# Mixing stage of a Perceiver layer: reordering four engines' queues, and expert 7's weights split on VectorE

**Profiler page.** How to read it: one execution, slowest core, us unless ns; L and a number is a source line. 1 busy time by engine, 2 the same in 40 slices (tenths; PEclk the granted TensorE clock), 3 DMA queues, 4 the chain that set the end, 5 groups by cost and what they waited for, 6 DMA issues and landing times.

```text
span 1141.3 us, 27538 instructions
## 1 busy us (share of the span) xinstructions
PE 952.1 (83%) x9069; PEld 717.1 (63%) x9070; DVE 711.0 (62%) x1433; ACT 555.4 (49%) x1186; POOL 738.8 (65%) x1032
## 2 busy tenths in 40 slices
PE   4655899999999999996758897884629999999994
PEld 3344677777777777775334555453428888888883
DVE  6423577777777777775669585955456557553343
ACT  0332466666666666664336463544306454545541
POOL 8489766666666666675237374667669999920495
PEclk9887799999999999998879898887959999999997
DMA  8001133322222232291000000210124555412325
GB/s 298 0 19 52 40 95 91 89 78 85 81 78 78 80 86 78 78 263 42 1 1 1 1 1 1 74 38 5 70 89 133 164 170 156 143 46 62 99 76 168
DMA packets 96411, 91.58 MB, mean 80 GB/s; under 512 B 4593, under 2 KB 89713, under 8 KB 96113
## 3 DMA queue, kind: packets, MB, share of 16 engines
q1 hardware_dynamic: 51824, 46.98, 13.7%
q0 software_dynamic: 7424, 25.17, 6.7%
q10 hardware_dynamic: 37120, 18.88, 6.0%
HBM read 53.79 MB, written 37.22 MB: 80 GB/s over the span
## 4 chain that ended last, share of the span: by engine, by line
PE 62%; POOL 14%; DVE 11%; issue 6%; ACT 5%; DMA 1%; POOLq 0%; DVEq 0%; SPq 0%; ACTq 0%
PE PS L1307 9%; PE PS L803 9%; PE PS L1288 8%; PE PS L1771 6%; PE PS L1800 6%; PE PS L1788 6%; PE PS L1761 5%; PE PS L1815 4%; POOL arena L1088 3%; POOL arena L315 2%; PE PS L901 2%; PE PS L1819 1%; DVE arena L1685 1%; PE PS L820 1%; PE PS L1729 1%
## 5 line engine op out<-in xcount | busy, mean ns | idle before, releaser
L1564 ACT ACTIVATE arena<-PS 128x640 f16<-128x640 f32 x128 | 90.1, 704 | 184.5 <-PE PS L1819 184.5
L803 PE MATMUL PS<-arena 128*128 128x512 f16 (+1 forms) x768 | 150.2, 358 | 16.9 <-POOL arena L315 8.8
L1250 DVE TENSOR_TENSOR arena<-arena 128x1024 f16<-128x1024 f32 x46 | 101.9, 2232 | 95.7 <-ACT arena L1137 95.7
L1666 DVE SCALAR_TENSOR_TENSOR arena<-PS,arena 128x640 f16<-128x640 f32 x128 | 105.4, 824 | 75.0 <-ACT arena L1564 75.0
L1288 PE MATMUL PS<-arena 128*128 x1104 | 124.6, 273 | 10.9 <-issue 10.9
L803 PEld LDWEIGHTS PS<-arena 128*128 128x128 f16 x768 | 78.4, 103 | 83.0 <-POOL arena L315 9.8
L1307 PE MATMUL PS<-arena 128*128 128x256 f16 x1104 | 127.0, 276 | 1.9 <-DVE arena L1204 1.6
L315 POOL TENSOR_TENSOR arena<-arena 128x512 f16<-128x512 f32 (+1 forms) x64 | 85.5, 1353 | 60.2 <-ACT arena L515 28.6
L1288 PEld LDWEIGHTS PS<-arena 128*128 128x128 f16 x1104 | 105.8, 98 | 29.7 <-issue 16.9
L1695 DVE TENSOR_REDUCE arena<-PS 128x2 f32<-128x514 f32 x128 | 88.7, 693 | 55.8 <-PE PS L1788 55.8
L1307 PEld LDWEIGHTS PS<-arena 128*128 x1104 | 106.9, 99 | 18.4 <-issue 4.0
(11 more groups left out here) (237 smaller groups left out, 1836.9 us busy)
## 6 DMA issues: line engine op xcount, KB each, us to landing
routed<-arena ACTq DMA_DIRECT2D x16, 1152.0 KB, 6.1
arena<-in_ctx_t SPq DMA_DIRECT2D x64, 257.0 KB, 2.8
arena<-in_w POOLq DMA_DIRECT2D x16, 1024.0 KB, 6.0
returned<-arena SPq DMA_DIRECT2D x1, 5888.0 KB, 27.3
arena<-routed SPq DMA_DIRECT2D x23, 256.0 KB, 2.8
returned<-arena SPq DMA_DIRECT2D x23, 256.0 KB, 2.2
arena<-in_b SPq DMA_DIRECT2D x23, 128.0 KB, 3.1
arena<-in_w_all SPq DMA_DIRECT2D x1, 2312.0 KB, 12.6
```

The lines of the kernel that those rows point to most:

```text
L803: ins = te.matmul(out, lhs(a), rhs(b), start=n == 0, stop=n == last)
L1250: v.tensor_tensor(hid16[:, par, f, LO], gel[:, f], hid16[:, par, f, HI], ALU.subtract).then_inc(g_lo, 1)
L1666: v.scalar_tensor_tensor(PT[:, LO], PS[:, 6:8].rearrange("p a n -> p (a n)")[:, 0:5 * P], P_SCALE, PT[:, HI], ALU.mult, ALU.subtract).then ...
```

**Old kernel.**

| | before |
|---|---|
| median of 3 runs | 1144.61 us (1143.01 to 1144.63) |
| the profiled execution | 1143.1 us, span 1141.3 us |
| TensorE busy over the span | 952.1 us (83%) |
| GpSimd, VectorE, ScalarE busy | 738.8, 711.0, 555.4 us |

**Reference program.**

```python
# x: (64, 32, 256); a layer of three blocks
x = x + cross_attention(layernorm(x), ctx)              # 16 heads, 257 context rows
x = x + rwkv(layernorm(x))                              # the "mixing stage"
x = x + experts(layernorm(x))                           # 8 experts, top 2

def rwkv(x):                                            # B=64, T=32, C=256, I=1024
    h = rmsnorm(x, ln1_w); sh = shift(h)                # shift: one row later, zero first
    k = mix(h, sh, k) @ W_key; v = mix(h, sh, v) @ W_value
    r = sigmoid(mix(h, sh, r) @ W_recept)
    x = x + r * wkv_scan(k, v, w, u) @ W_out            # time mixing
    h = rmsnorm(x, ln2_w); sh = shift(h)
    k2 = square(relu(mix(h, sh, k2) @ W_key2))          # channel mixing
    r2 = sigmoid(mix(h, sh, r2) @ W_recept2)
    return x + r2 * (k2 @ W_value2)

def experts(x):
    gate = softmax(x @ w_gate.T)                        # top_k(gate, 2) per row
    h = gelu(x @ W1[e] + b1[e]); y = h @ W2[e] + b2[e]
    return sum of the two chosen y, each times its gate
```

**Patch.** In steps 1 to 3 TensorE makes the receptance products (`channel_rows`) one tile at a time between keys 3 to 7, the scores after the keys, and `W_out` ahead of value tile 2. ScalarE takes `rw_high(1)` and the softmax exponent ahead of the next chunk's front rows. VectorE makes the gates ahead of `time_end`. In step 4 the routing of chunk 2 goes first on ScalarE and TensorE, and VectorE splits expert 7's `W1` and `W2` (`split_last`) in the place of GpSimd. GpSimd's scatters move to other places in steps 3 and 4.

```diff
@@ -399,49 +399,61 @@
                 if tm:
                     euv_of(s, 1)
                 if s < NC:
+                    if s == NC - 1:
+                        scatter(0, 0)
                     if cm:
                         k2_lo_of(range(3))
                     if tm:
                         rw_lo_of(0)
                     if cm:
                         k2_lo_of(range(3, FC))
+                        rw_lo_of(1)
                     if nx:
                         first_rs(s + 1)
-                    if s >= 3:
-                        scatter(s - 3, 0)
-                    if tm:
+                    if s == 0:
                         rw_lo_of(1)
-                    if s >= 3:
-                        scatter(s - 3, 1)
+                    if s == NC - 1:
+                        scatter(0, 1)
                     if tm:
                         pool.wait_ge(y_var, s + 1)
                         g.tensor_tensor(rs2, ve2, neghalf[:, 0:CT], ALU.pow).then_inc(y_rs, 1)
                     if nx:
                         euv_of(s + 1, 0)
+                    if s == NC - 1:
+                        third_rs()
                     if tm:
                         pool.wait_ge(h2_t, s + 1)
                         difference(d2T, h2T).then_inc(d2_t, 1)
-                    if cm:
+                    if cm and s < NC - 1:
                         third_rs()
+                    if s == NC - 1:
+                        scatter_tile(1, 0, 0)
+                        scatter_tile(1, 0, 1)
                 elif s == NC:
-                    pool.wait_ge(h2_n, NC)
-                    split_w1(NE - 1)
+                    scatter_tile(1, 0, 2)
+                    scatter_tile(1, 0, 3)
                     for f in range(FC):
                         k2_lo_of([f])
-                        scatter_tile(1, f // CT, f % CT)
+                        if f < CT:
+                            scatter_tile(1, 1, f)
+                        else:
+                            scatter_tile(2, 0, f - CT)
+                        if f == 4:
+                            pool.wait_ge(w1_ready, 1)
+                            load_w1(NE - 2)
+                    pool.wait_ge(w2_ready, 1)
+                    load_w2(NE - 2)
+                    scatter(2, 1)
                     third_rs()
-                    scatter(2, 0)
-                    scatter(2, 1)
                 else:
                     for a in range(NC - 1):
                         pool.wait_ge(routed_sent[a], 2 * CT * 16)
                         pool.sem_inc(chunks_in, 1)
                     scatter(NC - 1, 0)
                     scatter(NC - 1, 1)
-                    pool.wait_ge(back_ready, 1)
-                    split_w2(NE - 1)
                     pool.wait_ge(routed_sent[NC - 1], 2 * CT * 16)
                     pool.sem_inc(chunks_in, 1)
+                    pool.wait_ge(back_ready, 1)
 
             euv_of(0, 0)
             chunk_steps(step)
@@ -532,6 +544,21 @@
                     chunk = gate[:, r * CT:(r + 1) * CT]
                     a.activation(chunk, chunk, ACT.Exp).then_inc(sm_exp, 1)
 
+                def routed_columns():
+                    third_norm()
+                    act.wait_ge(x3_ps, r + 1)
+                    for k in range(KC):
+                        ins = a.activation(x3T[:, k], PS[:, 2 + k], ACT.Copy)
+                    ins.then_inc(x3_out, 1)
+
+                def channel_gates():
+                    for p in range(2):
+                        act.wait_ge(r2_ps, c * 2 + p + 1)
+                        a.activation(r2N[:, 2 * p:2 * p + 2], PS[:, 2 + p].rearrange("p (a n) -> p a n", a=2), ACT.Tanh,
+                                     scale=0.5 / WS).then_inc(r2_out, 1)
+
+                if s == NC:
+                    routed_columns()
                 if cm:
                     for m in range(2):
                         for k in range(KC):
@@ -540,45 +567,44 @@
                 if tm and cm:
                     value_out(s, 1)
                     gate_out(s, 1)
-                if rt:
-                    third_norm()
-                    act.wait_ge(x3_ps, r + 1)
-                    for k in range(KC):
-                        ins = a.activation(x3T[:, k], PS[:, 2 + k], ACT.Copy)
-                    ins.then_inc(x3_out, 1)
+                if rt and s != NC:
+                    routed_columns()
                 if cm:
+                    if s == NC:
+                        scores_out()
                     relu(0)
                     for f in range(1, FC + 1):
                         square(f - 1)
+                        if f == 3 and s == NC:
+                            channel_gates()
                         if f < FC:
                             relu(f)
                         square_hi(f - 1)
-                        if f == 3:
-                            for p in range(2):
-                                act.wait_ge(r2_ps, c * 2 + p + 1)
-                                a.activation(r2N[:, 2 * p:2 * p + 2], PS[:, 2 + p].rearrange("p (a n) -> p a n", a=2), ACT.Tanh,
-                                             scale=0.5 / WS).then_inc(r2_out, 1)
+                        if f == 1 and s == NC:
+                            exponent()
                         if f == 4 and tm:
                             rw_high(0)
-                        if f == 5 and rt:
+                    if s < NC:
+                        channel_gates()
+                        if rt:
                             scores_out()
-                        if f == 7 and s == NC:
-                            exponent()
                 else:
                     if tm:
                         rw_high(0)
                     if rt:
                         scores_out()
                         exponent()
+                if tm and s:
+                    rw_high(1)
+                if rt and s < NC:
+                    exponent()
                 if nx:
                     front_rows(s + 1)
                     front_high(s + 1)
                 if tm and s:
                     first_norm(s)
-                if tm:
+                if s == 0:
                     rw_high(1)
-                if rt and s < NC:
-                    exponent()
                 if tm:
                     act.wait_ge(y_rs, s + 1)
                     for i in range(CT):
@@ -750,10 +776,18 @@
                 rows = tiles_of(s, 0, CT)
                 own.mark(v.tensor_tensor(rows, rows, yN, ALU.add))
 
+            def split_last(f32, loaded, at_col, form, ready, **sizes):
+                dve.wait_ge(loaded, 16)
+                w = experts[:, NE - 1, at_col:at_col + W2_AT].rearrange(form, a=2, **sizes)
+                own.link(v.tensor_scalar(w[:, :, HI], f32, WS, None, ALU.mult))
+                v.scalar_tensor_tensor(w[:, :, LO], f32, WS, w[:, :, HI], ALU.mult, ALU.subtract).then_inc(ready, 1)
+
             def step(s, tm, cm, rt, nx):
                 c, r = s - 1, s - 2
                 if s == 1:
                     wkv_below(s, 0)
+                if s == NC:
+                    places(s - 3)
                 if cm:
                     dve.wait_ge(d2_t, s)
                     need(dve, mix2_lo, c * 4)
@@ -761,7 +795,7 @@
                         for k in range(KC):
                             v.scalar_tensor_tensor(fold((mix2f, top)[m][:, k]), fold(d2T[:, k]), vec[:, col, k:k + 1], h2T[:, k, :, 0:SQ],
                                                    ALU.mult, ALU.add).then_inc(mixed2, 1)
-                if s in (NC - 1, NC):
+                if s == NC - 1:
                     places(s - 3)
                 if tm:
                     if s != 1:
@@ -772,22 +806,23 @@
                 if tm:
                     wkv_below(s, 1)
                     wkv_ratio(s, 1)
+                if rt:
+                    gates_shift(r)
+                    gates(r)
+                if s == NC:
+                    dve.wait_ge(h2_n, NC)
+                    dve.wait_ge(mix2_lo, 4 * NC)
+                    split_last(w1f, w1_in, 0, "p (k a f) -> p k a f", w1_ready, k=KC)
+                    places(r)
+                    split_last(w2f, w2_in, W2_AT, "p (f a d) -> p f a d", w2_ready, f=FC)
+                if s > NC:
+                    places(r)
                 if nx:
                     front_low(s + 1)
-                if rt:
-                    gates_shift(r)
-                if s >= NC:
-                    gates(r)
-                if s > NC:
-                    places(r)
                 if tm:
                     time_end(s)
                 if cm:
                     channel_end(s, c)
-                if s == NC:
-                    places(r)
-                if rt and s < NC:
-                    gates(r)
 
             front_low(0)
             chunk_steps(step)
@@ -882,6 +917,12 @@
                     pe.wait_ge(kvr_out, 6 * min(s + 1, NC))
                     pe.wait_ge(y_in, min(s, NC))
```

(25 more changed lines are left out.)

**Effect.** The edit saved 0.74% of the run time.

The changed kernel took 1133.92 us (1133.15 to 1139.32, 5 runs) against 1143.33 us before: ratio 0.9926, interval 0.9905 to 0.9946. That is 9.4 us, where 27 us were forecast. The profiled execution has a span of 1132.1 us against 1141.3 us.

A forecast was written before the change was run, and what follows sets the result against it. No engine was taken to bound the mixing stage throughout, but the chain handing work from engine to engine. Savings of 12 (steps 1 and 2) + 7 (step 3) + 4 + 4 (step 4) = 27 us gave 1118 us, range 1106 to 1131.

The forecast's parts named there:

- the 12 of steps 1 and 2: Steps 1 and 2, mixing stage: keys first and an earlier W_out save 6 us a step, 12 us together.
- W_out can start near 695 us in step 2: Step 2, TensorE: with ScalarE's high half sooner, W_out starts near 695 us instead of 702.90 us.
- Keys first: Steps 1 and 2: keys ahead of receptance products and scores give back some 4 us a step of TensorE's starving at value tiles.
- A value tile moves behind W_out: Steps 1 and 2, TensorE: a value tile of about 2.8 us moves behind W_out, so 6 us a step are counted, not 8.
- Step 3, 7 us: Step 3: W_out, its norm and the next mix come about 7 us forward; gates no longer stand on VectorE between them.
- the same two effects: Step 3: keys first and the earlier W_out, as in steps 1 and 2, were to bring about 7 us.
- Step 4, 4 + 4 us: Step 4: routing of chunk 2 first gives about 4 us, GpSimd without the split of W1 another 4 us.
- The first half: Step 4: with routing first, chunk 2's transposes and the keys behind them no longer wait for ScalarE's third norm; about 4 us.
- The second half: Step 4: GpSimd without the split of W1 feeds low halves sooner; TensorE's 11 us of idle shrink by another 4 us.
- The other side: Every step: gates on VectorE, scatters on GpSimd and two VectorE splits eat the gain, add 3 us, 1148 us; slower had chance 0.03.

**Why the prediction was wrong: the gain of steps 1 and 2 turned into a new wait.**

The direction was right, the size was not: 1118 us (1106 to 1131) were forecast and 1133.92 us measured. Against the 27 us forecast the trace has 9.2 us. Each step is measured from the start of the transposes of `h2N` in the step before ("the mark") to the same transposes in the step itself; step 4's piece ends where the transposes of the third norm in step 5 start. Steps 1 and 2 gave 0.2 us of 12, step 3 7.0 of 7, step 4 0.8 of 8, and the experts 1.3 us that nobody forecast.

**The main cause.** Two thirds of the missing 18 us are the 12 of steps 1 and 2. The prediction said that W_out can start near 695 us in step 2, since its operand is ready then; that step failed. TensorE's queue has the next chunk's front transposes in front of W_out; they need ScalarE's front rows, these need GpSimd's `first_rs`, and the change put `first_rs` behind the last low half of the ratio (`rw_lo_of(1)`) on GpSimd. The description of the change names the move of the high half on ScalarE and not this one. I priced W_out by its own operand and did not follow what stands ahead of it in the same queue. The chain in step 1: ratio done at 634.20 us, low half until 636.09, norm until 637.99, front rows 638.02 to 640.09, transposes from 640.15, W_out at 641.91 us. Before, the transposes had no wait and W_out's own operand was the last to come:

```profile
635.65 1.04 PE L820 MATMUL PS<-arena 128*128 128x128 f32 x8
...
641.57 4.37 PE L803 MATMUL PS<-arena 128*128 128x256 f16 x24 [2.26 <-POOL arena L315]
```

TensorE now stood idle for 7.6 us ahead of the transposes in step 1 and for 5.0 us in step 2, waits that the kernel before did not have. With the norm moved ahead of the last low halves, two of them further than in the kernel before, and the front rows ahead of the ratio's high half, the kernel took 1122.97 us, 11 us less. Steps 1 and 2 were then 52.92 and 56.23 us against 59.29 and 61.38 before: 6.4 and 5.2 us, close to the 6 us a step that were forecast. So the new wait ate the gain. That the size then agrees is no proof of the terms behind it, which came out otherwise (below).

**Keys first would bring 4 us of the starving back in each step.** The waits for low halves did fall, from 11.6 to 6.2 us in three steps. But the 4 us were read from step 2, where ScalarE waits 3.76 us for key 3; in step 1, which has no scores, it waited 2.05 us. And what they gave did not reach the end of a step: with the old order of keys put back into the changed kernel it took 1130.49 us, 3.4 us less, steps 1 and 2 were 2.5 and 2.0 us shorter, and step 3 as long as in the changed kernel within 0.2 us. Of step 1's 2.5 us, 1.7 are VectorE's ratio, which ends that much later in the changed kernel; that it is stretched by the low halves beside it is read from the traces. The other 0.8 us and all of step 2's 2.0 us are the new wait again: TensorE idles 7.6 and 5.0 us ahead of the front transposes and not 2.8 and 0, and runs them and W_out at a lower clock. Whether keys first pays once the norm is early was not run.

**A value tile moves behind W_out and costs 2 us of the 8.** In step 2 W_out came 5.0 us nearer to the mark (44.17 against 49.16 us), of which 2.9 us were left, about as priced. In step 1 W_out came no nearer (47.20 against 47.12 us), so with one more tile behind it the step was 2.66 us longer. The tile's place is not to blame: with value tile 2 alone put back ahead of W_out in these two steps, the kernel took 1141.59 us and the steps 62.34 and 62.24 us, against 61.95 and 58.48 in the changed kernel.

**Step 3, 7 us.** The prediction gave the step 7 us for the same two effects, keys first and an earlier W_out. The size came out (7.03 us), but no run shows that these made it, and the agreement may be luck. W_out starts 8.1 us nearer to the mark there: at 756.56 us in the changed kernel,

```profile
719.63 2.74 DVE L796 SCALAR_TENSOR_TENSOR arena<-arena 128x512 f32<-128x512 f32 x4 [5.55 <-POOL arena L315]
...
756.56 2.79 PE L838 MATMUL PS<-arena 128*128 128x256 f16 x24 [0.99 <-POOL arena L315]
...
759.83 1.29 DVE L769 SCALAR_TENSOR_TENSOR arena<-PS,arena 128x512 f32<-128x512 f32 x2
...
767.22 1.31 PE L855 MATMUL PS<-arena 128*128 128x128 f32 x8 [2.62 <-ACT arena L611]
```

and 764.63 us in the kernel before, whose same pieces read:

```profile
721.61 6.65 DVE L762 SCALAR_TENSOR_TENSOR arena<-arena 128x512 f32<-128x512 f32 x4
...
764.63 2.78 PE L803 MATMUL PS<-arena 128*128 128x256 f16 x24
...
774.23 1.72 PE L820 MATMUL PS<-arena 128*128 128x128 f32 x8 [4.19 <-ACT arena L585]
```

The keys start 3.2 us sooner behind the mark (730.45 against 733.66 us), the last low half of the squared keys follows another 1.7 us sooner, and one value tile (2.8 us) less stands ahead of W_out. The 3.2 us come from the mix, which started 2.0 us later before and took 6.65 us and not 2.74. The excess is all in the last of its four operations, which takes 0.75 us elsewhere:

```profile
723.60 4.65 DVE L762 SCALAR_TENSOR_TENSOR arena<-arena 128x512 f32<-128x512 f32 x1
```

It started while GpSimd issued its second weight load (723.34 to 724.29 us) and ended 0.6 us behind the three low halves that GpSimd made next (until 727.69 us). That GpSimd's work stretched it is read from the trace and not isolated by a run.

Pieces put back one at a time don't split the 7 us: the old order of keys changes the step by 0.1 us, the old place of value tile 2 together with the scatters by 0.3 us, and the gates in their old place make it 1.1 us *shorter*, since now they hold VectorE when W_out is done (759.83 is where it gets free). In each of these kernels the mix of step 3 took 2.74 us and the keys started 15.3 us behind the mark, as in the changed kernel and not at 18.5 us as before. The pieces may mask each other; no run put two back at once, so what the 3.2 us hang on stays open. Nor was the ratio's high half put back, which ScalarE now makes at once behind the ratio (754.64 against 754.61 us) and made 3.7 us behind it before.

**Step 4, 4 + 4 us.** The first half nearly came: the keys start 12.0 us behind the mark and not 15.1, 3.1 us. The gates' move is part of it: with the gates back at the end of step 3 the mix started 2.5 us later and the piece was 3.4 us longer. The second half was turned round: from the first key to the end of the piece the changed kernel took 2.3 us more (41.20 against 38.91). GpSimd lost the split of W1, but not the scatters, which still stand between the low halves and now also ahead of the third norm's power: 2.6 us at that one point. With chunk 2's scatters behind the power the kernel took 1130.79 us, 3.1 us less, and the piece 4.4 us less. So the engine that I called relieved was still the one that ended last.

**The other side.** The fear that gates, scatters and splits would eat all of the gain and add 3 us did not come true; the gates did cost 1.1 us in step 3 (and gave 3.4 in step 4), the scatters of chunk 2 4.4 us in step 4. No run took the two splits off VectorE, so their price is not known.

**Open.** The experts' 1.3 us: the seven kernels with the changed code there took 287.8 to 290.3 us from their first transposes to the end, and the kernel before 289.0 us, so nothing of it can be put down to the split on VectorE.

**What to carry to other kernels.**

An operation starts when its operand is there and when everything ahead of it in its own queue has started; before a piece is pulled forward or pushed back, follow the operands of each neighbour that stays ahead of it, on all engines. Small links (a power of eight numbers) belong ahead of bulk work in a queue that serves several chains: here the power of the next chunk's norm, moved with the front rows that wait for it, gave 11 us, and that of the third norm 3 us; the whole change gave 9.4. Work that was relieved of a wait runs at a new time, so look at what it then runs beside.

**What the runs showed of the hardware.**

**VectorE beside GpSimd.** VectorE's scan of 128x528 takes 1.25 us with little beside it and 2.2 us under GpSimd's low halves. The same scan of step 1, before:

```profile
621.04 1.25 DVE L703 TENSOR_TENSOR_SCAN arena<-arena 128x528 f32<-128x528 f32 x1
```

and in the changed kernel, with GpSimd busy from 618.88 to 627.70 us; then, from step 4, one low half of GpSimd (1.15 us elsewhere) that starts 0.11 us behind VectorE's split of W1:

```profile
622.99 2.21 DVE L729 TENSOR_TENSOR_SCAN arena<-arena 128x528 f32<-128x528 f32 x1
...
793.86 2.29 DVE L783 SCALAR_TENSOR_TENSOR arena<-arena 128x2048 f16<-128x2048 f32 x1
...
793.97 3.20 POOL L315 TENSOR_TENSOR arena<-arena 128x512 f16<-128x512 f32 x1
```

The reciprocal, with one input, takes 3.35 us in either case. The Trainium skill, page "SBUF — State Buffer", section "Who interferes with whom", says that a VectorE instruction with two SBUF inputs contends with a GpSimd instruction that reads SBUF, and that the one that starts second waits. The rows agree: the low half's 3.20 us are 1.15 us of work and 2.05 us more, and the split was busy for another 2.18 us when it started.

**TensorE's clock behind the wait.** The changed kernel's step 1: stretch, length, busy us of TensorE, its weight loads, VectorE, ScalarE, GpSimd, then the granted clock.

```profile
640.10:641.90 1.80, 1.75 (x8) 1.70 (x9) 0.00 (x0) 0.00 (x0) 0.00 (x0) 0.50 0.04 9
641.90:646.10 4.20, 4.20 (x27) 3.17 (x25) 1.98 (x3) 3.04 (x6) 0.00 (x0) 0.62 0.00 0
646.10:651.00 4.90, 4.90 (x48) 4.40 (x46) 4.53 (x13) 0.00 (x0) 1.71 (x1) 1.00 0.00 0
```

Behind 7.6 us of idle the engine is granted 0.50 (1.2 GHz), then 0.62 as the mean of the next 4.2 us, then 1.00 (2.4 GHz). W_out took 4.33 us there and 2.79 us in the kernel with the norm moved ahead, where TensorE had not idled and was granted 1.00; the transposes took 1.97 and 1.04 us. So the wait of 7.6 us cost 2.5 us more behind it, which the prediction did not count.
